# Row statistics, normalising and block quantisation moved to other slots in a gated delta-rule attention and fp6 linear kernel

**Profiler page.** One profiled execution on the slowest core, in us unless ns is written; L12 is line 12 of the kernel. 1 busy time (PEld: TensorE's weight loads), 2 busy tenths in 40 slices (PEclk: granted clock), 3 DMA queues, 4 the chain that ended last, 5 costly groups with the idle time before them and its releaser, 6 DMA issues.

```text
span 680.0 us, 32882 instructions; the slowest of 8 cores (672.2 to 680.0 us)
## 1 busy us (share of the span) xinstructions
PE 562.5 (83%) x14475; PEld 387.2 (57%) x14475; DVE 537.9 (79%) x1292; ACT 305.6 (45%) x891; POOL 293.1 (43%) x411
## 2 busy tenths in 40 slices
PE   1268447978699789999899989998999899959995
PEld 0155235756476567557765766566756765645542
DVE  1686896879887896899979997998799979965552
ACT  2246231654247437643574348434843474233321
POOL 4004424033765516362737263725552555262341
PEclk9977767987899889999999999998999999969998
DMA  6600010012000200000200020002000100020001
GB/s 188 217 1 1 2 32 1 4 35 67 2 3 5 65 3 3 4 3 20 80 4 4 19 80 6 3 18 80 4 3 4 65 4 4 17 81 4 20 32 46
DMA packets 10324, 21.05 MB, mean 31 GB/s; under 512 B 963, under 2 KB 963, under 8 KB 10182
## 3 DMA queue, kind: packets, MB, share of 16 engines
q1 hardware_dynamic: 10182, 18.95, 8.9%
HBM read 14.75 MB, written 4.19 MB: 28 GB/s over the span
## 4 chain that ended last, share of the span: by engine, by line
DVE 43%; PE 28%; issue 10%; ACT 10%; POOL 8%; DMA 1%; POOLq 0%; SPq 0%; DVEq 0%; ACTq 0%
DVE outer L1130 10%; DVE inv L1134 10%; PE bank L510 6%; ACT z_q L836 6%; DVE acc L1043 5%; PE bank L512 5%; PE bank L511 5%; POOL k_norm L1457 4%; PE chain_ps L557 3%; PE bank L545 3%; DVE inv L1114 2%; DVE inv_t L1140 2%; PE o_ps L557 2%; DVE v_tok L1107 1%; DVE k_tok L1100 1%
## 5 line engine op out<-in xcount | busy, mean ns | idle before, releaser
L1043 DVE SCALAR_TENSOR_TENSOR acc<-bank,params,acc 128x255 f32<-128x255 f32 (+2 forms) x288 | 118.6, 469 | 0.0
L1134 DVE TENSOR_TENSOR inv<-inv,outer 128x30 f32<-128x30 f32 (+14 forms) x240 | 88.6, 369 | 8.0
L1130 DVE TENSOR_TENSOR outer<-inv 128x30 f32<-128x30 f32 (+14 forms) x240 | 88.6, 369 | 6.8
L759 ACT ACTIVATE u_sb<-chain_ps 128x128 f32<-128x128 f32 x64 | 17.9, 280 | 114.5 <-PE chain_ps L557 114.4
L603 PE MATMUL bank<-w_o,o_gated 128*128 128x512 f32 x128 | 65.7, 630 | 3.3 <-DVE acc L1043 1.9
L623 PE MATMUL bank<-w_f,late_rows 128*128 128x512 f32 x128 | 64.8, 632 | 0.0
L545 PE MATMUL bank<-kq 32*32 32x64 f32 x2048 | 56.7, 223 | 2.6 <-issue 2.6
L755 ACT ACTIVATE rhs<-chain_ps 128x128 f32<-128x128 f32 x64 | 17.8, 278 | 78.2 <-PE chain_ps L557 78.2
L763 ACT ACTIVATE state<-state_ps 128x128 f32<-128x128 f32 x64 | 17.6, 275 | 77.3 <-PE state_ps L557 77.1
L557 PE MATMUL chain_ps<-rhs,inv_t 32*32 32x32 f32 x2048 | 31.6, 199 | 25.0 <-DVE inv_t L1145 22.8
L1489 POOL TENSOR_TENSOR o_rstd<-o_var,minus_half 128x16 f32<-128x16 f32 x16 | 46.5, 2917 | 13.3 <-DVE o_var L1156 13.2
(11 more groups left out here) (183 smaller groups left out, 1519.6 us busy)
## 6 DMA issues: line engine op xcount, KB each, us to landing
x_in<-in_x_dram SPq DMA_DIRECT2D x8, 512.0 KB, 4.5
late_rows<-in_x_dram SPq DMA_DIRECT2D x7, 512.0 KB, 5.8
out_dram<-late_rows SPq DMA_DIRECT2D x12, 256.0 KB, 2.1
late_rows<-in_L_attn_Wk_dram SPq DMA_DIRECT2D x4, 256.0 KB, 5.3
late_rows<-in_L_attn_Wq_dram SPq DMA_DIRECT2D x4, 256.0 KB, 8.2
late_rows<-in_L_attn_Wv_dram SPq DMA_DIRECT2D x4, 256.0 KB, 8.0
late_rows<-in_L_attn_Wg_dram SPq DMA_DIRECT2D x4, 256.0 KB, 8.4
z_q<-in_L_ffn_weight_dram SPq DMA_DIRECT2D x2, 512.0 KB, 6.7
```

The costliest lines, as they stand in the source:

```text
L1043: dve.scalar_tensor_tensor(a[:, m, lag:], b[:, m, 0:G - lag], conv_w[:, t, 2 * half + m, j:j + 1], a[:, m, lag:], ALU.mult, ALU.add).then_ ...
L1130: dve.tensor_tensor(o, inv[:, j + 1:, j:j + 1].broadcast_to([P, n, j]), inv[:, j:j + 1, 0:j].broadcast_to([P, n, j]), ALU.mult).then_inc(s ...
L1134: dve.tensor_tensor(inv[:, j + 1:, 0:j], inv[:, j + 1:, 0:j], o, ALU.add).then_inc(s.sem, 1)
```

**Starting point.**

- time, median of 3 runs: 681.27 us (680.1 to 681.28)
- profiled execution: its time, its span: 681.85 us, 680.0 us (slowest core; others from 672.2)
- TensorE matmul busy: 562.5 us (83%)
- VectorE busy: 537.9 us (79%)
- ScalarE busy: 305.6 us (45%)
- GpSimd busy: 293.1 us (43%)
- granted TensorE clock, mean of a core: 0.925 to 0.942
- chain that ended last: VectorE 43%, TensorE 28%, issue 10%, ScalarE 10%, GpSimd 8%

**Task.**

```python
def l2norm(x, eps=1e-06):
    return x * jax.lax.rsqrt(jnp.sum(x * x, axis=-1, keepdims=True) + eps)
...
# attention on layernorm(x); H = 16 heads of d = 32
q = l2norm(jax.nn.silu(causal_conv1d(x @ Wq, cq_w, cq_b)).reshape(B, T, H, d))
q = q / jnp.sqrt(jnp.asarray(d, x.dtype))
k = l2norm(jax.nn.silu(causal_conv1d(x @ Wk, ck_w, ck_b)).reshape(B, T, H, d))
v = jax.nn.silu(causal_conv1d(x @ Wv, cv_w, cv_b)).reshape(B, T, H, d)
gate = (x @ Wg).reshape(B, T, H, d)
beta = jax.nn.sigmoid(x @ Wb)[..., None]

def step(S, qkvb):
    q_t, k_t, v_t, b_t = qkvb
    err = (v_t - jnp.einsum('bhk,bhkv->bhv', k_t, S)) * b_t
    S = S + jnp.einsum('bhk,bhv->bhkv', k_t, err)
    o_t = jnp.einsum('bhk,bhkv->bhv', q_t, S)
    return (S, o_t)
...
o = o * jax.lax.rsqrt(jnp.mean(o * o, axis=-1, keepdims=True) + 1e-05) * nw
o = o * jax.nn.silu(gate)
return o.reshape(B, T, D) @ Wo
...
# linear layer: rows and weight rounded to fp6 (e2m3) by blocks of 32
scales = jnp.maximum(jnp.max(jnp.abs(blocks), axis=-1) / FP6_E2M3_MAX, eps)
q = _nearest_on_grid(blocks / scales[..., None], _GRID)
...
out = xd @ wd.T + bias
...
x = x + _layernorm(_L0_attn_ref(_layernorm(x, axis=-1), ...), axis=-1)
x = x + _layernorm(_L0_ffn_ref(_layernorm(x, axis=-1), ...), axis=-1)
```

**Patch.** The statistics of x + y move on VectorE from slot 0 of the next pass to slots 17 and 19 of the same pass, woven between the elimination steps. GpSimd makes their rstd and shift at the end of the pass's list instead of near its start. Normalising moves to slots 1 and 2, maximum and scale to slot 4, division to slots 5 and 6, rounding to slot 8. The lists beside the last recurrence are changed to match. No arithmetic changes.

```diff
--- before.py
+++ after.py
@@ -877,8 +877,8 @@
                         square_y(g2, (12, 15).index(n))
 
                 def last_part(n):
-                    if n in (4, 5):
-                        norm_x1(g3, n - 4)
+                    if n in (1, 2):
+                        norm_x1(g3, n - 1)
                     if n in (17, 20):
                         square_f(g3, (17, 20).index(n))
 
@@ -892,8 +892,8 @@
                             front_part(3 * c + n)
                         if tail:
                             tail_part(3 * c + n)
-                        if (end or weight_half) and 3 * c + n in (7, 8):
-                            divide_rows(g3, 3 * c + n - 7)
+                        if (end or weight_half) and 3 * c + n in (5, 6):
+                            divide_rows(g3, 3 * c + n - 5)
                         if (end or weight_half) and 3 * c + n == 14:
                             move_d(g3, 0)
                             move_d(g3, 1)
@@ -916,8 +916,8 @@
                 if n == 0:
                     for h in range(NT):
                         square_o(last - 1, h)
-                if n in (5, 6):
-                    norm_x1(last - 2, n - 5)
+                if n in (1, 2):
+                    norm_x1(last - 2, n - 1)
                 if n in (9, 13):
                     square_y(last - 1, (n - 9) // 4)
                 if n == 12:
@@ -1180,9 +1180,8 @@
                 dve.scalar_tensor_tensor(f_rows[g][:, n], bank[bank_no[f"f{n}"]][:], row_scale["f"][:, n:n + 1], x1_rows[g][:, n],
                                          ALU.mult, ALU.add).then_inc(out_made.sem, 1)
 
-            def norm_x1_stats(g):
-                for n in range(NT):
-                    yield from norm_stats("ln2", g, n, x1_rows[g], (x1_made.sem, x1_made.after(g, n + 1)))
+            def norm_x1_stats(g, n):
+                return norm_stats("ln2", g, n, x1_rows[g], (x1_made.sem, x1_made.after(g, n + 1)))
 
             def quantise_part(g, n, part):
                 s = quant_made[n]
@@ -1259,13 +1258,13 @@
                             turn_o(g2, h)
                     if n in (16, 18):
                         add_residual(g2, (n - 16) // 2)
+                    if n in (17, 19):
+                        return (norm_x1_stats(g2, (n - 17) // 2),)
                     return ()
 
                 def last_part(n):
-                    if n == 0 and end:
-                        return (norm_x1_stats(g3),)
-                    if n in (6, 9):
-                        return quantise_both(g3, {6: range(0, 3), 9: (4,)}[n])
+                    if n in (4, 8):
+                        return quantise_both(g3, {4: range(0, 3), 8: (4,)}[n])
                     return ()
 
                 for n in range(3 * NC):
@@ -1307,7 +1306,7 @@
                         quantise_half(g, n, (k,))
 
             def x1_stats(g, n):
-                weave(norm_stats("ln2", g, n, x1_rows[g], (x1_made.sem, x1_made.after(g, n + 1))))
+                weave(norm_x1_stats(g, n))
 
             def finish_o(g, n):
                 scale_o(dve, g, n)
@@ -1315,8 +1314,6 @@
                 gate_o(dve, g, n)
 
             weave(*(o_variance(last - 1, n) for n in halves))
-            for n in halves:
-                x1_stats(last - 2, n)
             finish_o(last - 1, 0)
             quantise_rows(last - 2, range(0, 3))
             finish_o(last - 1, 1)
@@ -1511,9 +1508,6 @@
                 halves = range(NT)
                 if rec:
                     scale_inverse(g1)
-                if end:
-                    for n in halves:
-                        make_rstd("ln2", g3, n)
                 if tail:
                     for n in halves:
                         invert_o_norm(g2, n)
@@ -1543,6 +1537,9 @@
                     scale_values(g0)
                 if end:
                     scale_f(g3, 1)
+                if tail:
+                    for n in halves:
+                        make_rstd("ln2", g2, n)
                 if i == 0:
                     centre_wo()
                 if i == 1:
@@ -1559,8 +1556,6 @@
 
             scale_inverse(last)
             invert_o_norm(last - 1, 0)
-            for n in halves:
-                make_rstd("ln2", last - 2, n)
             invert_o_norm(last - 1, 1)
             scale_y(last - 1, 0)
             make_rstd("ln2", last - 1, 0)
```

**Outcome.** New time over old: 1.0292, so slower.

The kernel after takes 700.34 us (median; 699.56 to 702.74) against 681.27 us before. Run against each other on one chip the ratio is 1.0292, with a 95% interval of 1.0257 to 1.0326. The profiled execution's slowest core spans 699.1 us. Medians and ratios are of executions in the faster of the program's two states, and a fourth execution of the kernel before, of 687.64 us, is not among the three whose median stands here. The forecast was slower, 689 us, with an upper end of 695: the direction was right and the size was not.

A forecast was written before the change was run, and what follows sets the result against it. It took TensorE to wait for VectorE's inverse, then VectorE for TensorE from first solve to last gram. 681.3 + 6 (statistics) + 6 (divisions) - 2 (end), less something for slack, gave 689 us; 681.5 to 695 in 8 of 10 cases.

The forecast's parts named there:

- The statistics cost 1.0 us a pass in the inverse, +6 us.: VectorE's inverse, which TensorE waits for: two moved statistics add 0.5 us each, 1.0 us a pass in six passes, +6 us.
- Taking them out of the start of a pass brings nothing, since VectorE waits there.: Start of a pass: removing the statistics' 1.84 us of VectorE work only lengthens its wait for the beta tanh.
- The divisions delay the third gram by 1.2 us and the inverse behind it: ScalarE: two 3.50 us runs ahead of the second query half's silu; 1.0 us in five to seven passes, +5 to +7.
- The maxima move ahead, and that time is in the TensorE stretch.: First solve to last gram, where VectorE waits for TensorE: the 1.59 us wait for normalised rows goes, without gain.
- Behind the last inverse the earlier normalising gives back 1 to 3 us.: Past the last inverse, where TensorE's recurrence rules: earlier normalising gives back 1 to 3 us, entered as -2.
- Something off for slack.: Whole kernel: an amount taken off the summed terms for slack the forecaster could not see, giving 689 us.
- The way named to the other side: VectorE bounds the pass start: 1.84 us and part of 1.59 us return in five passes, divisions harmless; 676 us; faster: 0.13.

**Why the prediction was right in direction and short in size.**

**The main cause** of the loss is the divisions' new place on ScalarE. Two runs of 16 small divisions, 3.50 us each, stood behind the silu of the second query half and now stand ahead of it and of two moves of the recurrence (the z move, which feeds the solve, and the u move, which feeds the update). With the divisions put back, and the rounding behind them, the kernel took 691.04 us instead of 700.34, a ratio to the kernel before of 1.0124 (1.0080 to 1.0167) instead of 1.0292 (1.0257 to 1.0326). The second cause is the statistics' place inside the inverse: with the statistics alone moved the ratio was 1.0089 (1.0051 to 1.0127). With both taken off, it was 1.0007 (0.9977 to 1.0037).

- *The statistics cost 1.0 us a pass in the inverse, +6 us.* Right. One of them lengthened a pair of elimination steps from 0.88 to 1.35 us, the eight inverses grew from 258.2 to 263.7 us, and the change of place alone cost 0.9%, 6 us. With the statistics cut to 32 of 512 columns there, the mean span of the eight cores fell from 693.6 to 687.0 us.
- *Taking them out of the start of a pass brings nothing, since VectorE waits there.* Right. The kernel before with these statistics cut to 32 columns, 5 us of work less, gave a ratio of 1.0000 (0.9976 to 1.0024).
- *The divisions delay the third gram by 1.2 us and the inverse behind it; 1.0 us in five to seven passes, +5 to +7 us.* This is the step that failed: the mechanism was right, and the term was mis-sized. It measured 1.7%, some 11 us (9.7 us by the mean spans); in the traces the time from TensorE's first update of a pass to the next inverse, which the statistics leave alone, grew from 214.8 to 224.4 us over seven passes, 1.4 us a pass. I had added up ScalarE's list only to the silu and compared that with one start on TensorE. I had left out that the first run alone makes TensorE wait for the z move: in the sixth pass it solved chunk 2 by 1.28 us late, and the third gram began 2.11 us late, of which 1.23 us reached the inverse. With only the first half divided sooner a TensorE wait of 1.27 us stood there, the ratio was 1.0198 (1.0137 to 1.0259), and that time was 219.7 us, about half of the growth. The second run adds the other half. All seven passes have divisions, those with the weight's halves too.
- *The maxima move ahead, and that time is in the TensorE stretch.* Right: VectorE's wait for the normalised rows fell from 23.2 to 6.6 us over the kernel, and its wait for grams rose from 18.4 to 38.7 us.
- *Behind the last inverse the earlier normalising gives back 1 to 3 us.* Wrong. VectorE finished sooner and then waited 9.67 us for the output projection's scale, where it had waited 0.79; the stretches ahead of the first and behind the last inverse together were 1.8 us longer on the slowest core and 0.6 us in the mean of the cores, which no run here tells from noise.
- *Something off for slack.* The sum came to 691.3 us, and I took 2.3 more off without a row for it. With the end's gain and that slack left out, and the divisions at their measured 10 us, the sum is 681.3 + 6 + 10 = 697. The 3 us up to the 700.34 measured may be the slowest core's clock: in the profiled executions I estimate that at some 3 us (last section).

The way named to the other side, a start of the pass bound by VectorE, is ruled out by the same ratio of 1.0000 of the kernel before with statistics over 32 columns.

**What to carry to other kernels.**

Moving work sooner on an engine that executes in order puts it ahead of something: look up what then stands behind it, and who waits for each of those, not only for the last. A half-idle engine (ScalarE, 45% busy) cost some 10 us here, by 7 us of work a pass put ahead of two moves of 0.28 us on the recurrence's loop. And ask of each place which engine ends the stretch that it lies in: the same statistics were free at the start of the pass, where VectorE waits for others, and cost 0.47 us each inside the inverse, where the others wait for VectorE.

**What the runs showed that I had not expected.**

TensorE's granted clock after its wait for the inverse isn't the same in every pass. Windows of 5.5 us from the first solve of the last pass, before and then after (us, busy of each engine, PEclk, DMA share, GB/s):

```profile
534.70:540.20 5.50, 5.48 (x135) 4.77 (x136) 5.21 (x14) 3.40 (x11) 4.08 (x12) 1.00 0.45 144
```

```profile
548.60:554.10 5.50, 5.49 (x122) 4.26 (x123) 4.02 (x10) 2.75 (x7) 1.63 (x4) 0.69 0.43 146
```

At 1.00 (2.4 GHz) the matmuls of the key and query projections start 0.11 us apart and the first update begins some 5.7 us after the turn; in the other window they start 0.21 us apart, at 1.2 GHz, for the first 3 us, and the update begins at 7.2 us. TensorE had idled 2.39 us for the inverse in the first case and 2.59 us in the second. The Trainium skill (TensorE: Matmul & The Clock Gate, section Part 1: The HAM clock gate) has these two levels, the lower one after idling; the rows agree, but in the traces of this case waits from 1.6 to 3.2 us led to either level. It is worth 1.5 us a pass, and it isn't the cause of the loss: over the eight cores the first update came early in 20 of 56 passes before and 17 of 56 after. In the experiments it was 4 to 26 of 56, which alone can set two mean spans up to 4 us apart (an estimate: 22 passes of 1.5 us over eight cores). It does make the slowest core a noisy witness: on core 4, the slowest in both profiles, it was 3 of 7 before and 1 of 7 after, some 3 us of the 19.1 between the two spans. What decides it from pass to pass stays open.
